# Part of the histogram by ScalarE's signs in the sort, and another placing of MLP passes and dense units

### Which function is being tuned?

```python
msg_base = relu(edge_attr @ W1.T + b1) @ W2.T + b2       # (50000, 64)
h = x                                                     # (100000, 64)
for _ in range(4):
    msg = msg_base * h[dst]
    agg = segment_sum(msg, src, num_segments=100000)
    h = gru_cell(agg, h)      # sigmoid r and z, tanh n: (1 - z) * n + z * h
out = layernorm(x + h)        # over the 64 features
```

### Which lines change?

ScalarE makes the two factors of the first 179 histogram tiles as Square, Relu and Sign (steps of +1 and -1, differenced later over 785 columns, one more than before): 9 tiles ahead of the MLP, 5 with its first passes, 79 between the sort's transposes and 86 beside DVE's remaining 213, which become "less than" tiles of 0 and 2. All 50 MLP passes run in the sort; before, some of them ran in the histogram. Stage A has 172 units (74 of the second step instead of 49), the ticks 440 instead of 490, with none in every eighth tick. Edge rows are copied from tick 43 of stage A on instead of 12, and 14 of 49 stores of x rows move into its first ticks.

```diff
+LO1 = LO + 1
-ROW_AT = 12
+ROW_AT = 43
 ROW_STEP = 43
-XI_BEFORE = GROUPS
+XI_BEFORE = 35
+XI_AT = 1
+XI_STEP = 44
+REST_EVERY = 8
+HIST_EARLY, MLP_FIRST, HIST_FIRST = 9, 5, 5
+MLP_TURNS = (0, 2, 0, 2, 0, 2, 1, 2, 1, 2, 1, 2, 2, 3, 0, 6, 0, 6, 0, 7, 0, 6, 0, 0)
+HIST_TURNS = (2, 3, 2, 4, 3, 4, 2, 3, 3, 3, 3, 4, 3, 4, 0, 10, 0, 8, 0, 10, 0, 8, 0, 0)
+HIST_SORT = HIST_EARLY + HIST_FIRST + sum(HIST_TURNS)
+HIST_REST = TILES - HIST_SORT
+HIST_DVE = HIST_REST * 5 // 7
+HIST_ACT = TILES - HIST_DVE
...
 def dense_units():
-    units = [(2, j) for j in range(B_TILES) if j // 2 % 2 == 1]
+    units = [(2, j) for j in range(B_TILES) if j // 2 % 4 == 3]
...
+        UNIT_AT = [tick for tick in range(len(TICK)) if tick % REST_EVERY != REST_EVERY - 1]
+        UNIT_AT += range(len(TICK), len(TICK) + ND - len(UNIT_AT))
...
-                while xi_at < i // 2 - 1:
+                while xi_at < (i - 3) * 2 // 5:
...
-                if xi_at < GROUPS:
+                if xi_at < GROUPS and n >= XI_AT + XI_STEP * (xi_at - XI_BEFORE) // 16:
...
+            def count_act(a):
+                pe.wait_ge(S["signs_ready"], a + 1)
+                for h, (at, cols) in enumerate(LO_HALVES):
+                    mm = nc.tensor.matmul(bank[6 + h][:, 0:cols], act_hi[a % 3], act_lo[a % 3][:, at:at + cols],
+                                          start=(a == 0), stop=(a == HIST_ACT - 1), skip_group_check=True)
+                mm.then_inc(S["signs_used"], 1)
...
-            for c in range(TILES):
-                pe.wait_ge(S["ones_ready"], c + 1)
...
+            for d in range(HIST_DVE):
+                count_dve(d)
+                if counted - HIST_SORT < (d + 1) * (HIST_ACT - HIST_SORT) // HIST_DVE:
+                    count_act(counted)
+                    counted += 1
...
+            def signs(a):
+                if a >= 3:
+                    act.wait_ge(S["signs_used"], a - 2)
+                nc.scalar.activation(act_sq[a % 2], iota_hi, ACT.Square, bias=hi_f[:, a:a + 1], scale=-1.0).then_inc(S["hi_squared"], 1)
+                nc.scalar.activation(act_lo[a % 3], iota_lo, ACT.Sign, bias=lo_f[:, a:a + 1], scale=-1.0)
+                act.wait_ge(S["hi_squared"], a + 1)
+                nc.scalar.activation(act_hi[a % 3], act_sq[a % 2], ACT.Relu, bias=ones_f[:, 0:1], scale=-1.0).then_inc(S["signs_ready"], 1)
...
-            for c in range(TILES):
-                if c >= NOL:
-                    dve.wait_ge(S["ones_used"], c - NOL + 1)
-                TS(one_hi[c % 4], iota_hi, hi_f[:, c:c + 1], None, ALU.is_equal)
-                TS(one_lo[c % NOL], iota_lo, lo_f[:, c:c + 1], None, ALU.is_equal).then_inc(S["ones_ready"], 1)
+            for d in range(HIST_DVE):
+                c = HIST_ACT + d
+                if d >= NOL:
+                    dve.wait_ge(S["ones_used"], d - NOL + 1)
+                TS(one_hi[d % 4], iota_hi, hi_f[:, c:c + 1], None, ALU.is_equal)
+                TS(one_lo[d % NOL], iota_lo, lo_f[:, c:c + 1], 2.0, ALU.is_lt, ALU.mult).then_inc(S["ones_ready"], 1)
...
```

More of the change, by code:

```diff
@@ L57 @@
 NOL = 4
-ROW_AT = 12
+ROW_AT = 43
 ROW_STEP = 43
-XI_BEFORE = GROUPS
+XI_BEFORE = 35
+XI_AT = 1
+XI_STEP = 44
 PAUSE = 8
+REST_EVERY = 8
 NORM_AT = 402
-def a_units():
-    units = [(1, 0), (1, 1), (1, 2), (2, 0)]
-    for j in range(4, A_TILES + 2, 2):
-        units += [(1, i) for i in (j - 1, j) if i < A_TILES] + [(2, j - 2)]
+HIST_EARLY, MLP_FIRST, HIST_FIRST = 9, 5, 5
[5 more added lines that the diff above has]
+HIST_ACT = TILES - HIST_DVE
+def a_units():
+    units, at, due, j = [], {}, [], 0
+    while j < A_TILES or due:
+        late = due and len(units) - at[due[0]] >= 3
+        if late and (units[-1][0] == 1 or len(units) - at[due[0]] >= 4 or j == A_TILES):
+            units.append((2, due.pop(0)))
+        elif j < A_TILES:
+            at[j] = len(units)
+            units.append((1, j))
+            if j % 4 != 3:
+                due.append(j)
+            j += 1
+        else:
+            units.append((2, due.pop(0)))
     return units
 def dense_units():
-    units = [(2, j) for j in range(B_TILES) if j // 2 % 2 == 1]
+    units = [(2, j) for j in range(B_TILES) if j // 2 % 4 == 3]
     return units + [(3, j) for j in range(B_TILES)] + [(4, j) for j in range(B_TILES)]
@@ L153, in carve @@
                 assert at[0] <= size, (at[0], size)
-                return a if dt == F32 else a.bitcast(dt)
+                return a if dt == F32 else a.bitcast(dt)[:, 0:cols]
             return carve, at
@@ L228, in gnn_program @@
         over = at[0]
+        at[0] = 3 * GW
+        iota_lo = carve(LO1, F16)
+        iota_hi = carve(P, F16)
+        hi_f = carve(TILES)
+        lo_f = carve(TILES)
+        sum_f = carve(LO1)
+        assert at[0] <= over, (at[0], over)
+        at[0] = over
         R = [carve(GW) for b in range(2)]
@@ L234, in gnn_program @@
         cnt_f = carve(LO)
-        acc_f = carve(LO)
+        acc_f = carve(LO1)
         node_f = carve(LO)
+        act_lo = [carve(LO1, BF16) for b in range(3)]
+        act_hi = [carve(P, BF16) for b in range(3)]
+        act_sq = [carve(P, BF16) for b in range(2)]
+        map_end = at[0]
+        at[0] -= 3 * ((LO1 + 1) // 2) + 3 * HID + P
         pos_i = carve(LO, I32)
         pos_a = carve(LO, I32)
+        at[0] = max(at[0], map_end)
         s8 = carve(A_TILES)
@@ L291, in gnn_program @@
         block = ctx.enter_context(nc.Block())
-        W_DMAS = 6 + 3 + 2 + 3 + 10 + 6
+        W_DMAS = 6 + 3 + 1 + 3 + 10 + 6
         def uses(n, nb):
@@ L312, in turn_list @@
                 if L != lay:
-                    res.append((kk[k], 0 if m >= 15 else (len(ls) + 1) // 4 if len(ls) > 3 else 0))
+                    res.append(kk[k])
                     k ^= 1
                     if m >= 15:
-                        res.append((pp[p], (len(ls) + 1) // 2))
+                        res.append(pp[p])
                         p ^= 1
@@ L323, in turn_list, with hist_share @@
                     k ^= 1
-            return res + [(kk[k], 0), (pp[p], 0)]
+            return res + [kk[k], pp[p]]
         TURNS = turn_list()
-        MLP_FIRST = 5
-        MLP_SORT = MLP_FIRST + sum(w for _, w in TURNS)
-        MLP_TILES = (TILES - 16) // (GROUPS + 1 - MLP_SORT)
+        assert len(TURNS) == len(MLP_TURNS) == len(HIST_TURNS) and MLP_FIRST + sum(MLP_TURNS) == GROUPS + 1
+        def hist_share(passes, tiles, i):
+            return tiles * (i + 1) // passes - tiles * i // passes
+        LO_HALVES = ((0, LO // 2), (LO // 2, LO1 - LO // 2))
         ROW_TICK = {ROW_AT + ROW_STEP * g // 16: g for g in range(GROUPS)}
@@ L344, in gnn_program, with unit_at, units_to, norm_group_at @@
         AT = {k: tick for tick, k in enumerate(TICK) if k is not None}
+        UNIT_AT = [tick for tick in range(len(TICK)) if tick % REST_EVERY != REST_EVERY - 1]
+        UNIT_AT += range(len(TICK), len(TICK) + ND - len(UNIT_AT))
+        UNIT = {tick: m for m, tick in enumerate(UNIT_AT)}
+        def unit_at(tick):
+            return UNIT.get(tick)
+        def units_to(tick):
+            return sum(1 for at in UNIT_AT if at <= tick)
+        def norm_group_at(tick):
+            m = UNIT.get(tick)
+            return (m - NB) // 4 if m is not None and m >= NB and (m - NB) % 4 == 3 else None
         def slot_at(tick):
             return TICK[tick] if 0 <= tick < len(TICK) else None
-        DENSE_TICKS = ND + 12
+        DENSE_TICKS = UNIT_AT[-1] + 13
         TICKS = max(len(TICK) + 4, DENSE_TICKS, NORM_AT + 3 * PAIRS + 1)
@@ L372, in _ @@
             sp.dma_start(src_get_i, src_get).then_inc(S["cols_loaded"], 16)
+            sp.dma_start(src_cnt_i, src_cnt).then_inc(S["cnt_loaded"], 16)
             sp.wait_ge(S["zeros_set"], 1)
@@ L537, in _ @@
             load_mask(0)
-            for m in range(3):
-                load_dense(m)
+            for tick in range(3):
+                load_dense(unit_at(tick))
             for tick in range(TICKS):
@@ L547, in _ @@
                     load_mask(k // 2 + 1)
[L548 to L554, removed]
+                m = unit_at(tick + 3)
+                if m is not None:
+                    load_dense(m)
+                m = unit_at(tick - 4)
+                if m is not None and m < NB:
+                    store_dense(m)
+                q = norm_group_at(tick - 9)
+                if q is not None:
                     if q >= 1:
@@ L685, in mlp, with count_dve @@
                     mm.then_inc(S["base_summed"], 1)
+            def count_act(a):
[4 more added lines that the diff above has]
+                mm.then_inc(S["signs_used"], 1)
+            def count_dve(d):
+                pe.wait_ge(S["ones_ready"], d + 1)
+                for h, (at, cols) in enumerate(LO_HALVES):
+                    mm = nc.tensor.matmul(bank[6 + h][:, 0:cols], one_hi[d % 4], one_lo[d % NOL][:, at:at + cols],
+                                          start=False, stop=False, skip_group_check=True)
```

(160 more changed lines are left out.)

32 lines of the change are left out of this document (5 added, 27 removed).

### What does the profiler show before the change?

The page is one execution under the profiler, slowest core; times in us unless marked ns, Lnnn a source line. Parts: engine busy times, 40 slices in busy tenths (PEclk is TensorE's granted clock), DMA queues, the critical chain, the costliest instruction groups (busy, mean ns, idle before and its releaser), DMA issues. The chain is left out here.

```text
span 3871.1 us, 58972 instructions
## 1 busy us (share of the span) xinstructions
PE 3125.4 (81%) x15098; PEld 2228.2 (58%) x15249; DVE 3259.6 (84%) x8099; ACT 2233.1 (58%) x5147; POOL 2801.6 (72%) x2757
## 2 busy tenths in 40 slices
PE   5679839999978888888888888888899998756662
PEld 3332214444457777666677676777777777644452
DVE  7889926777769999988999898988899999998883
ACT  2210028888866666666666666666666666444452
POOL 7787756777757777577777577777576666777777
PEclk8779969999989999999999999999999999888886
DMA  7973597887856666556666566666554455333331
GB/s 96 128 83 49 63 127 229 240 242 238 243 150 150 151 153 152 142 143 147 148 150 150 141 153 148 149 148 150 135 136 132 131 132 136 105 114 115 112 110 50
DMA packets 714042, 548.77 MB, mean 142 GB/s; under 512 B 434422, under 2 KB 590673, under 8 KB 713711
## 3 DMA queue, kind: packets, MB, share of 16 engines
q1 hardware_dynamic: 625903, 444.35, 46.8%
q0 software_dynamic: 87808, 100.64, 13.3%
HBM read 328.56 MB, written 218.81 MB: 141 GB/s over the span
## 5 line engine op out<-in xcount | busy, mean ns | idle before, releaser
L592 POOL DMA_INDIRECT early<-table,src_row x1176 | 1197.4, 1018 | 500.8 <-issue 372.8
L802 PE MATMUL psum<-gate_w,early 128*128 128x256 f32 x3136 | 747.9, 382 | 0.0
L802 PEld LDWEIGHTS psum<-gate_w,early 128*128 128x128 f32 x3136 | 602.4, 192 | 121.5 <-issue 3.0
L819 PE MATMUL psum<-dense,gate_pair 128*128 128x256 f32 x1960 | 528.5, 393 | 170.1 <-ACT dense L963 170.0
L819 PEld LDWEIGHTS psum<-dense,gate_pair 128*128 128x128 f32 x1960 | 363.7, 193 | 259.0 <-ACT dense L963 212.5
L659 POOL DMA_INDIRECT out_dram<-msgb,rep_idx x392 | 418.0, 1066 | 127.5 <-issue 127.2
L592 POOL DMA_INDIRECT early<-xm,src_node x392 | 398.7, 1017 | 151.7 <-issue 119.2
L1354 DVE TENSOR_TENSOR_SCAN early<-early,psum 64x512 f32<-64x512 f32 x392 | 495.9, 1265 | 14.7 <-PE psum L789 13.2
L592 POOL DMA_INDIRECT early<-edge_rows,edge_idx x392 | 377.5, 963 | 163.4 <-issue 139.8
L592 POOL DMA_INDIRECT msgb<-x_dram,early x392 | 405.3, 1034 | 119.4 <-issue 119.1
L826 PE MATMUL psum<-dense,gate_pair 128*128 128x256 f32 x980 | 331.8, 421 | 177.3 <-DVE dense L1397 175.9
(11 more groups left out here) (197 smaller groups left out, 6729.1 us busy)
## 6 DMA issues: line engine op xcount, KB each, us to landing
dense<-table SPq DMA_DIRECT2D x487, 128.0 KB
early<-run_mask SPq DMA_DIRECT2D x196, 256.0 KB
table<-early SPq DMA_DIRECT2D x147, 256.0 KB
early<-table SPq DMA_DIRECT2D x147, 256.0 KB
table<-dense SPq DMA_DIRECT2D x146, 256.0 KB, 3.6
table<-dense SPq DMA_DIRECT2D x292, 128.0 KB
xm<-dense SPq DMA_DIRECT2D x98, 260.0 KB
early<-slot_x SPq DMA_DIRECT2D x98, 256.0 KB, 3.0
```

Of the source, the lines that this page charges most:

```text
L592: pool.indirect_dma_start(out=o, out_offset=None, in_=rows, in_offset=bass.IndirectOffsetOnAxis(ap=idx, axis=0)).then_inc(s, 16)
L802: mm = nc.tensor.matmul(slot_gates[k % 2][:, u, :], X[k % 2][:, u * P:(u + 1) * P], gate_w[:, :], start=False, stop=(u == 3), skip_group_c ...
L819: mm = nc.tensor.matmul(bank[5][:, g * BW:(g + 1) * BW], gate_pair[:, g * P:(g + 1) * P], hTb[m % 3], start=True, stop=True)
```

### How long did it take before?

| what | value |
|---|---|
| time of the profiled execution | 3872.82 us |
| its span | 3871.1 us |
| busy: TensorE, DVE, ScalarE, GpSimd | 3125.4, 3259.6, 2233.1, 2801.6 us |
| granted TensorE clock, mean | 0.943 |
| x gathers on GpSimd | to 530 us |
| TensorE idle before stage A | about 505 to 558 us |
| stage A, 147 units | about 558 to 1108 us, 3.74 us a unit; TensorE busy 92 to 93% |
| ticks of steps 1 to 4 | about 1108 to 3320 us; DVE busy 86 to 95% |
| scatter of the output | about 3320 to 3871 us; GpSimd busy 76% |

### What was predicted before the run?

GpSimd, issuing 2,744 indirect DMAs in program order, was taken to bound the kernel; cuts of about 12, 16.6, 25 and 30 us in its idle stretches summed to about 80 us, giving 3780 us, range 3735 to 3840.

### What happened to the run time?

The edit cost 4.2% of the run time.

The kernel after took 4023.85 us (median of four runs, 4021.46 to 4031.82) against 3860.47 us before: a ratio of 1.042, 95% interval 1.0402 to 1.0438. The change is slower by about 163 us. The profiled execution spans 4020.9 us, at a mean granted TensorE clock of 0.91 instead of 0.943.

A forecast was written before the change was run, and what follows sets the result against it.

The forecast's parts named there:

- bring the map 120 us forward: Histogram: 392 DVE tiles, 263 us, fall to 213, 143 us, so the map comes about 120 us earlier.
- gave 20 us back to a longer sort: Sort: some 20 us lost, as TensorE has 93 tiles and all of the MLP between transposes.
- 3.74 us a unit, 643 us: First dense stage: its 172 units take 643 us, at the 3.74 us a unit that 147 took.
- where I had said 425: Start of the first dense stage: near 425 us instead of 558.
- 263 us for 392 tiles: Histogram before the change: 392 DVE tiles of 0.428 + 0.243 = 0.67 us take 263 us.
- 1068: End of the first dense stage: near 1068 us, when the edge rows end too.
- 12, 16.6 and 25 us: GpSimd's idle: 12 of 24.58 us before edge rows, all 16.6 for ScalarE's row copies, 25 of 32.5 before x rows go.
- the 30 that I had forecast: Fourth step: the rest in every eighth tick takes perhaps 30 of GpSimd's 70.9 us behind DVE's messages.
- The way to slower that I named: Histogram does not shrink (785 columns slower, or crowded sort eats gain); units end 55 us or more later; near 3885 us; slower 0.06.

### Why was the prediction wrong?

**The main cause: counting the sign tiles in lock step stretched the sort, so that stage A started later instead of earlier.** A sign tile is one of the histogram tiles whose factors ScalarE makes; the lock step is between TensorE and ScalarE. I forecast the histogram to bring the map 120 us forward and gave 20 us back to a longer sort. The sort grew by 200 us (last transpose at 449 us, 249 before). Moving nothing but the place where TensorE counts a sign tile, two tiles later in its program, cut TensorE's wait for the signs in the sort from 118 to 10 us, and brought the last transpose to 278 us and the kernel from 4024 to 3851 us, below the time before (0.9978 of it, 0.9963 to 0.9993).

**The step that failed was the cost of the sort.** I had weighed TensorE's work against the sort's length and left out the order of two programs. Each MLP pass already goes to ScalarE and back. A sign tile put behind the pass on both engines makes one chain of it: TensorE's pass, ScalarE's copy of it, ScalarE's 1.72 us of signs, TensorE's count, and only then the next pass, 7.29 us a round. Neither engine is full (TensorE 270 us and ScalarE 176 us busy in 393; TensorE waits 118 us for signs), and DVE waits 222 us for transposes that stand behind this chain in TensorE's queue. The MLP is the small part: with all of it but no sign tile in the sort the last transpose came at 274 us, 25 us late. That alone is about what I gave to both; the sign tiles took 175 us more.

ScalarE's share I had not priced at all. The Trainium skill, "ScalarE: Activation LUTs", section "What ACT_TABLE_LOAD costs", gives about 280 ns + 0.833 ns an element for an ACTIVATE with a per-partition bias; the trace agrees, 940 ns for 785 columns and 390 to 394 ns for 128.

**The clock made it worse, and was not the main part.** In the stretched sort TensorE's clock was granted at 0.55, near its lower level of 1.2 GHz, with waits of up to 2.2 us for signs in its rounds; before the change the sort had 0.72. With idle matmuls in those waits, and the chain as it was, the clock was granted at 0.80 and the last transpose came at 390 us: 59 of the 171 us between 449 and 278. The other 112 us or so came back only with the order. The Trainium skill, "TensorE: Matmul & The Clock Gate", section "HAM oscillation — how this bites in real kernels", tells of a kernel whose waits for a DMA throw TensorE back to the low clock in every step of its loop. No run here shows that case; this trace shows the low clock beside waits for another engine.

**A second term was too small: 172 units.** I took 3.74 us a unit, 643 us. They took 691 us in the kernel after (597.6 to 1288.5), and 697 with the count two tiles later: 4.0 us each. In 460 us of the stage TensorE was busy 405 us, against 426 before. It waited 74 us for DVE's new states ahead of the transposes back, against 32 before without the one long wait at its start. That two second-step units now often follow each other, at a smaller distance from the units they need, could be why; it was not tried. The dense part alone, put into the kernel before, ended stage A 135 us later and cost 2.76%. It needs a stage A whose units run on some 130 us earlier than from 558 us; it got one that ran on 40 us later.

**That stage A came at 427 us with the count two tiles later, where I had said 425, is luck.** My terms, 120 us off the histogram and 20 us on the sort, give 558 - 120 + 20 = 458. The histogram shrank by 91 us (211 to 121) and not by 120. I had added up the mean times of DVE's instructions, 263 us for 392 tiles, which overlap: the whole stretch before lasted 211 us. The sort took 29 us more. Together, with the shorter gaps around the histogram, stage A's first matmul moved by 67 us, from 494 to 427. The other 64 of the 131 us, from 494 to 558, are mostly a wait of 55 us inside stage A that I had not counted: before, its loads stood behind the stores of x rows. It went with the 14 stores that the change moved.

**Why the early start would still have won only 9 us.** With the count two tiles later stage A starts at 427 us and ends at 1124, not at 1068. The gathers of x rows with their map follow it at 1129 us, 25 us later than before the change (1103). I had put down 12, 16.6 and 25 us, some 54 in all, to shorter gaps ahead of that point; they became a loss of 25. GpSimd stood 61.6 us ahead of the edge rows (24.6 before), since the last x store now stands behind tick 36 of stage A, and 28.7 us ahead of the x rows (32.5 before), until the copy of node numbers in tick 172. The ticks then win 49 us, more than the 30 that I had forecast. So this kernel, too, lies outside my range of 3735 to 3840 us.

**What held.** GpSimd's program order carries the delay through: x gathers 189 us later, output scatter 151 us later, end 150 us later in the spans. With a rest in every eighth tick the waits for DVE's messages fell by 37 us (70.9 to 34.0), where I said 30; with the units in the ticks left as they were, the rest of the change took only 2 us from them (68.6). 785 columns ran no slower on DVE than 784.

**The way to slower that I named** had the crowded sort in it, at 3885 us and with a chance of 0.06 for slower. Its size was off: I let the sort eat the gain, and the time came out 139 us above that.

### What carries over to other kernels?

When two engines that run in order exchange work in both directions, write down the round: what each waits for, in the order of its own program. Here, work added behind an existing exchange on both engines was paid as a sum, not as a maximum. Let the consumer run a tile or two behind, as far as the buffers allow, and look at the engine that is queued behind the round (here DVE, waiting for transposes). And a change that lengthens one stage on the credit of an earlier start is two bets: with the start where it had been, the longer stage cost 2.8% by itself. Look also for what a store or a copy is tied to: one that moves into a later tick takes along everything that waits for it.

### What did the runs show of the hardware?

In a chain with gaps TensorE's clock was granted at 0.55 over 393 us. It was 0.81 with the same work when TensorE counted two tiles later (its waits for signs fell from 118 to 10 us), and 0.80 when matmuls that nobody needs ran in the gaps. Filling the gaps gave back 59 us although it added 798 matmul rows to TensorE's 747 in the sort. The MLP's matmuls of 512 columns (fp32) took 1057 ns each, as a median, in the kernel after, and 693 ns with the count two tiles later. A round of pass and sign tile took 7.29 us in the kernel after (304.98 to 312.27 us) at a granted clock of 0.50, and one with the gaps filled 4.98 us (199.99 to 204.97 us), at 1.00.
